# A layer's normalised tokens are transposed in f32 instead of bf16

## The chip, the cores and the metric

The kernel runs on one Trainium2 chip, on 8 cores, each with its own 1024 of the 8192 tokens. The metric is the device time of the slowest core, in microseconds. TensorE is called PE here, ScalarE ACT, VectorE DVE, GpSimd POOL and SyncE SP, as in the profile.

## The reference

One transformer layer, post-norm, in f32, on x of shape (1, 8192, 2048):

```python
y = layernorm(x + attention(x))      # windows of 512, 32 heads of 64, DoG bias, sinks; then @ Wo
base   = y @ weight.T
probs  = softmax(y @ router_w.T)     # 8 experts, the best 2, renormalised
Ax     = y @ lora_A                  # 8 experts of rank 16
out    = layernorm(y + base + 2.0 * (Ax * w_dense) @ lora_B)
```

## The kernel before

Each core has 1024 tokens of its own (eight tiles of 128) and 512 of the window ahead. All matmuls take bf16 operands and sum in f32 in PSUM. The kernel has three stages.

**Attention** (until about 641 us): 16 pairs of heads, with the projections K, Q and V woven in. The result lies transposed in `AT`, 16 blocks of 1024 columns, one block per 128 features.

**Output projection and first norm** (until about 735 us): `wo_group(t, oc)` (L567) is 16 matmuls of 512 columns for tile t and column group oc of four. `add_chunk` (L585) adds the bank to the f32 tile `R1[t]` on DVE (L588) and takes statistics (L594). After a tile's fourth group `norm1` (L610) runs: the aggregate on DVE (L600), two one-column steps on ACT (L602, L605), and the normalisation of the whole tile in place on DVE (L613). `R1[t]` then holds y in f32, which is needed again as the residual.

**Router, FFN and second norm** (the rest): these matmuls need y with the features on the partitions. So y is cast to bf16 (`y_cast`, L619, on ACT, L620, into one of two buffers `YB`), and transposed by PE, 128x128 at a time, into one PSUM bank (`y_transpose`, L625, transposes at L627): eight blocks fill the bank as bf16, and ACT copies the 1024 columns into `AT` (L631), over the attention results of the same tile. That is two halves per tile, 16 in all. `psT` and `psV` are two views, bf16 and f32, of that one bank, so every fill waits for the last copy out of it (`psT_free`). `scx_transpose` (L669) uses the same bank, with a copy on ACT (L674).

`router(t)` is 16 matmuls of 136 columns (L644), then a chain of small steps on DVE with one on ACT (L658). `ffn_main(t, oc)` (L677) is 16 matmuls of 512 columns (L681), `ffn_low` (L687) one more (L689), followed by `add_chunk`, and after a tile's fourth column group by `norm2` (L698): two small ACT steps and then half a tile normalised on ACT (L711) and half on DVE (L715), and the output DMA on SP.

The order is written out by hand, and each engine runs its queue in order. Tiles 0 to 3 are finished first. While PE does the output projection of tiles 4 to 7 (16 groups), the eight halves of tiles 0 to 3 are put behind the groups 3 to 10, one each. Then come routers 0 to 3 and the first FFN groups. The halves of tiles 4 to 7 come one ahead of a loop over the remaining FFN groups of tiles 0 to 3, and one behind each of its rounds 0 to 6, with routers 4 to 7 behind rounds 1, 3, 5 and 7. `norm2(0)` is issued in round 6, ahead of that round's half. The lines of this order:

```python
for idx, (t, oc) in enumerate(rest):
    ffn_low(t, oc, *ffn_main(t, oc))
    if idx < 7:
        y_transpose(4 + (idx + 1) // 2, (idx + 1) % 2)
    if idx in (1, 3, 5, 7):
        router(4 + idx // 2)
    if idx >= 8:
        scx_transpose(idx - 4)
```

The functions that the diff touches:

Of the kernel before, what the change touches and what calls it, by code (L numbers as in the profile page):

```python
# [10 lines left out]
ACT = mybir.ActivationFunctionType  # L11

NCORES = 8
DM = 2048
# [18 lines left out]
class Plan:  # L33
# [9 lines left out]
    def put(self, eng, fn, after=(), mark=False, dma=False):  # L43
        after = [t for t in after if t is not None]
        signal = None
        if dma:
            ring = DMA_RING[eng]
            sem = ring[self.turn[eng] % len(ring)]
            self.turn[eng] += 1
            if self.value[sem]:  # L50
                after.append((sem, self.value[sem]))
            self.value[sem] += 16
            signal = (sem, 16)
        elif mark:
            sem = ENGINE_SEM[eng]
            self.value[sem] += 1
            signal = (sem, 1)
        waits = []
        for s, v in after:
            if eng == "T" and s == "sT":  # L60
                continue
            if self.waited[eng].get(s, 0) < v:
                self.waited[eng][s] = v
                waits.append((s, v))
        self.queue[eng].append((fn, waits, signal))
        return (signal[0], self.value[signal[0]]) if signal else None
# [45 lines left out]
def build_program(nc):  # L112
# [21 lines left out]
    def take(n):  # L134
        off = top[0]
        top[0] += (n + 15) // 16 * 16
        assert top[0] <= NB, top[0]
        return off

    XT = [take(8192) for _ in range(3)]  # L140
    AT = take(16384)
# [16 lines left out]
    IDB = take(128)  # L158
# [8 lines left out]
    R1 = [WV[0], WK[0], WV[1], WK[1]] + [LATE1 + 4096 * t for t in range(4)]  # L167
    WT = [LATE1 + 16384, WO0, XT[0], XT[1]]
    ART = LATE1 + 16384 + 8192
    BTT = ART + 2176  # L170
    YB = [BTT + 2048, BTT + 4096]
    SCX = [YB[1] + 2048 + 128 * k for k in range(4)]
    SCT = [SCX[3] + 128 + 128 * k for k in range(8)]
    RTS = [SCT[7] + 128 + 128 * k for k in range(2)]
    assert LATE0 + 16384 <= LATE1 and RTS[1] + 128 <= LATE2

    def b(off, *dims, row=0, rows=128):
        return bass.AP(sb, row * NB + off, [[NB, rows]] + [list(d) for d in dims])

    def f(off, *dims, row=0, rows=128):  # L180
        return bass.AP(sf, row * NF + off // 2, [[NF, rows]] + [list(d) for d in dims])
# [3 lines left out]
    psV = ctx.enter_context(nc.psum_tensor("psT", [128, 512], F32))  # L185
    psT = psV.bitcast(BF16)
# [3 lines left out]
    def p(t, off, *dims, row=0, rows=128):  # L190
        pitch = 1024 if t is psT else 1536 if t is psS[0] or t is psS[1] else 512
        return bass.AP(t, row * pitch + off, [[pitch, rows]] + [list(d) for d in dims])

    plan = Plan()
    put = plan.put

    def load_cast(dst, src, row0, cols, width, after=(), c0=0):
        return put("G", lambda g: g.dma_start(  # L198
            out=b(dst, [1, width]),
            in_=bass.AP(src, row0 * cols + c0, [[cols, 128], [1, width]])),  # L200
            after=after, dma=True)
# [40 lines left out]
    def fill_zero(g):  # L242
# [4 lines left out]
    t_id = put("G", lambda g: g.affine_select(  # L247
        b(IDB, [1, 128]), b(IDB, [1, 128]), [[-1, 128]], ALU.is_equal, regs["zero"],
        base=0, channel_multiplier=1), after=[t_i0], mark=True)
# [15 lines left out]
    def col(k, n=1, step=1):  # L265
        return f(DGP + 2 * k, [step, n], rows=32)

    def vop(fn, *after):
        return put("V", fn, after=after, mark=True)

    def sop(fn, *after):
        return put("S", fn, after=after, mark=True)
# [8 lines left out]
    t = vop(lambda v: v.tensor_scalar_mul(az, z, -1.0), t_dog)  # L281
    t = vop(lambda v: v.tensor_tensor(az, az, z, ALU.min), t)
    t = sop(lambda s: s.activation(ez, az, ACT.Exp), t)
    t = vop(lambda v: v.tensor_scalar_add(dz, ez, 1.0), t)
    tl = sop(lambda s: s.activation(lz, dz, ACT.Ln), t)
    t = vop(lambda v: v.tensor_scalar_add(dz, dz, -1.0), t, tl)
    t = vop(lambda v: v.tensor_single_scalar(eq, dz, 0.0, ALU.is_equal), t)
    t = vop(lambda v: v.tensor_tensor(dz, dz, eq, ALU.add), t)
    t = vop(lambda v: v.tensor_tensor(lz, lz, eq, ALU.add), t, tl)
    t = vop(lambda v: v.reciprocal(dz, dz), t)  # L290
    t = vop(lambda v: v.tensor_tensor(lz, lz, dz, ALU.mult), t)
    t = vop(lambda v: v.tensor_tensor(lz, lz, ez, ALU.mult), t)
    t = vop(lambda v: v.scalar_tensor_tensor(out=sp, in0=z, scalar=0.0, in1=lz,
                                             op0=ALU.max, op1=ALU.add), t)
    t = vop(lambda v: v.tensor_scalar_mul(sp, sp, SQ2), t)
    t = vop(lambda v: v.reciprocal(ac, sp), t)
# [7 lines left out]
    def row(off, c0=0, n=GW):  # L304
        return f(off + 2 * c0, [1, n], rows=32)
# [6 lines left out]
    t = vop(lambda v: v.tensor_scalar(row(GG), row(TA), na1, ncc, ALU.mult, ALU.add),  # L312
            t1, t_n1, t_n2)
    t = vop(lambda v: v.scalar_tensor_tensor(out=row(GG), in0=row(TU), scalar=col(3),
                                             in1=row(GG), op0=ALU.mult, op1=ALU.add), t, t2)
    t = vop(lambda v: v.memset(row(GG, 0, 128), BIG), t)
# [48 lines left out]
    def release(k, tok):  # L365
        bank_free[k] = tok
        bank_ready.append(k)
        return tok
# [67 lines left out]
    at_tok = {}  # L436
# [84 lines left out]
    psT_free = [None]  # L521
# [36 lines left out]
    ln_tok = {}  # L558
# [46 lines left out]
        return put("S", lambda s: s.activation(f(ls + 64, [1, 1]), f(ls + 66, [1, 1]), ACT.Exp,  # L605
                                               scale=-0.5), after=[l], mark=True)

    yb_tok, yb_free = {}, {0: None, 1: None}

    def norm1(t):  # L610
        ls = LNS[t]
        rs = ln_scales(t)
        ln_tok[t] = r_tok[t] = put("V", lambda v: v.tensor_scalar(  # L613
            f(R1[t], [1, DM]), f(R1[t], [1, DM]), f(ls + 60, [1, 1]), f(ls + 64, [1, 1]),
            ALU.subtract, ALU.mult), after=[rs, stat_tok[t]], mark=True)
        if t in (4, 5):
            y_cast(t)

    def y_cast(t):  # L619
        yb_tok[t] = put("S", lambda s: s.activation(b(YB[t % 2], [1, DM]), f(R1[t], [1, DM]),  # L620
                                                    ACT.Copy),
                        after=[ln_tok[t], yb_free[t % 2], late_tok[0]], mark=True)
    yt_tok = {}

    def y_transpose(t, half):  # L625
        for k in range(8):
            tok = put("T", lambda e, k=k: e.transpose(  # L627
                p(psT, k * 128, [1, 128]), b(YB[t % 2] + (half * 8 + k) * 128, [1, 128]),
                b(IDB, [1, 128])), after=[yb_tok[t], psT_free[0], t_id], mark=(k == 7))
        yb_free[t % 2] = tok  # L630
        yt_tok[t] = psT_free[0] = put("S", lambda s: s.activation(  # L631
            b(AT + half * 8 * 1024 + t * 128, [1024, 8], [1, 128]),
            p(psT, 0, [128, 8], [1, 128]), ACT.Copy), after=[tok], mark=True)
        if half == 1 and t + 2 in ln_tok:
            y_cast(t + 2)

    scx_tok, scx_free = {}, dict.fromkeys(range(4))
    sct_tok = {}
# [2 lines left out]
    def router(t):  # L641
        k, bank = next_bank()
        for i in range(NI):
# [21 lines left out]
        scx_tok[t] = release(k, vop(lambda v: v.tensor_tensor(  # L665
            b(SCX[t % 4], [16, 8], [1, 16]), p(tens, off + 8, [16, 8], [1, 16]),
            f(rs + 80, [1, 8], [0, 16]), ALU.mult), w9, scx_free[t % 4]))

    def scx_transpose(t):  # L669
        tok = put("T", lambda e: e.transpose(  # L670
            p(psT, 0, [1, 128]), b(SCX[t % 4], [1, 128]), b(IDB, [1, 128])),
            after=[scx_tok[t], psT_free[0], t_id], mark=True)
# [62 lines left out]
    def wo_unit(t, oc, i0=0, i1=NI):  # L735
        feed.add(lambda k: wo_group(t, oc, i0, i1, k))

    late_tok = [None]
    art_tok, btt_tok = [None], [None]
    t_rep = [None, None]  # L740

# [144 lines left out]
    late = [pv_last[15], at_tok[15, 1], e_tok[U, 0], e_tok[U, 1]]  # L886
# [2 lines left out]
    wt_tok[0] = load_cast(WT[0], wt_in, 0, NI * 512, 8192, after=late)  # L889
    art_tok[0] = load_cast(ART, ar_in, 0, NI * 136, NI * 136, after=late)  # L890
    btt_tok[0] = load_cast(BTT, bt_in, 0, DM, DM, after=late)
    late_tok[0] = at_tok[15, 1]
    for k in range(2):
        t_rep[k] = vop(lambda v, k=k: v.memset(f(RTS[k] + 32, [1, 8]), HUGE), *late)
    feed.drain()

    y_cast(0)
    y_cast(1)
    idx = 0
    for oc in range(4):  # L900
        for t in range(4, 8):
            for w in wo_group(t, oc):
                pass
            idx += 1
            if 3 <= idx < 11:
                y_transpose((idx - 3) // 2, (idx - 3) % 2)
        if oc < 3:
            wt_tok[oc + 1] = load_cast(WT[oc + 1], wt_in, (oc + 1) * 128, NI * 512, 8192,
                                       after=[wo_done[oc]])
    for t in range(4):  # L910
        router(t)
    held = [(t, 0) + ffn_main(t, 0) for t in range(2)]
# [9 lines left out]
    held.append((1, 1) + ffn_main(1, 1))  # L922
    for h in held[2:]:
        ffn_low(*h)
    y_transpose(4, 0)
    rest = [(t, oc) for oc in range(1, 4) for t in range(4)][2:]
    for idx, (t, oc) in enumerate(rest):
        ffn_low(t, oc, *ffn_main(t, oc))
        if idx < 7:
            y_transpose(4 + (idx + 1) // 2, (idx + 1) % 2)  # L930
        if idx in (1, 3, 5, 7):
            router(4 + idx // 2)
        if idx >= 8:
            scx_transpose(idx - 4)
# [75 lines left out]
```

How the kernel before makes its waits and increments, by code:

```python
            def run(eng):  # L70
                for fn, waits, signal in items:
                    for s, v in waits:
                        eng.wait_ge(sems[s], v)
                    ins = fn(eng)
                    if signal is not None:
                        ins.then_inc(sems[signal[0]], signal[1])
# [870 lines left out]
    def finish_all(y):  # L947
        ins = None
        for s in DMA_RING["Y"]:
            if plan.value[s]:
                ins = y.wait_ge(sems[s], plan.value[s])
        return ins
```

## Time and profile before

| what | value |
|---|---|
| median of 3 runs | 874.34 us (873.76 to 876.27) |
| profiled execution: span of the slowest core (core 2) | 876.8 us |
| the same execution: spans of the eight cores | 868.7 to 876.8 us |
| mean granted clock of TensorE, core 2 | 0.981 |
| busy: PE, DVE, ACT, POOL | 814.2, 492.1, 453.1, 123.9 us |

The profile shows one execution, on its slowest core, and gives no time for it beside the spans. Times in rows are microseconds from the start of the span, unless marked ns. A row of the timeline has start, duration, engine, line, operation, and what it writes and reads; brackets give the idle time of the engine before it and what ended that. The end of a matmul is modelled (a matmul's record is longer than what it takes from the queue), so the pitch of PE is read from starts. PEld is PE's weight load, PEclk the share of 2.4 GHz that was granted.

### The profile page before, as it was taken

The numbers are of one execution on the slowest core, as the hardware profiler recorded it, in microseconds if no ns is written. First come the engines' busy times: TensorE is split into PE (matmuls) and PEld (weight loads), VectorE is DVE, ScalarE is ACT, GpSimd is POOL, SyncE is SP. The second block draws the span as 40 slices with busy tenths as digits, with TensorE's granted clock in tenths as the row PEclk, the third lists the DMA queues.
The fourth block names the chain that finished last, engine by engine and source line by source line (L and its number), as shares of the span: only waits on it lengthen the run. The fifth ranks groups of instructions, "written<-read, shape, count | busy, mean of one in ns | idle before, by whom it ended". The sixth has DMA issues, their size and how long they took to land.

```text
span 876.8 us, 17337 instructions; the slowest of 8 cores (868.7 to 876.8 us)
## 1 busy us (share of the span) xinstructions
PE 814.2 (93%) x5556; PEld 462.1 (53%) x5637; DVE 492.1 (56%) x1276; ACT 453.1 (52%) x993; POOL 123.9 (14%) x233
## 2 busy tenths in 40 slices
PE   3599999979999999999999999998799999998995
PEld 1345565656656647656556566563344445454443
DVE  2026666646666666666666666656565436546443
ACT  2145676746767667676777676765400512134101
POOL 7001302302122031030130114002000000000000
PEclk9889999999999999999999999999799999999998
DMA  9999999797697697797898869739939465003212
GB/s 125 161 168 146 90 137 140 84 141 112 86 173 115 88 158 93 129 151 97 129 114 130 139 130 175 118 74 166 191 84 220 106 121 97 1 1 145 96 49 96
DMA packets 150857, 104.72 MB, mean 119 GB/s; under 512 B 115024, under 2 KB 138576, under 8 KB 149232
## 3 DMA queue, kind: packets, MB, share of 16 engines
q0 software_dynamic: 32544, 53.52, 41.0%
q1 hardware_dynamic: 118224, 50.08, 33.0%
q8 instruction: 47, 0.77, 0.4%
q14 instruction: 42, 0.34, 0.2%
HBM read 117.53 MB, written 8.49 MB: 144 GB/s over the span
## 4 chain that ended last, share of the span: by engine, by line
PE 80%; DMA 6%; DVE 4%; issue 4%; ACT 3%; POOL 1%; SPq 1%; DVEq 0%; ACTq 0%; POOLq 0%
PE psS L379 11%; PE psS L681 10%; PE psS L410 9%; PE psP L410 8%; PE psS L562 8%; PE psP L392 8%; PE psP L379 6%; PE psS L447 5%; PE psT L542 4%; DMA sb<-xt 4%; PE psT L516 4%; PE psS L392 3%; PE psP L562 2%; DMA sb<-sb 2%; ACT sb L492 1%
## 5 line engine op out<-in xcount | busy, mean ns | idle before, releaser
L462 DVE CUSTOM_DVE_ANT_0 sb<-psS,sb 128x640 f32<-128x640 f32 x256 | 218.7, 882 | 170.5 <-PE psS L447 141.4
L492 ACT ACTIVATE sb<-sb 128x641 bf16<-128x641 f32 x256 | 212.3, 830 | 114.9 <-DVE sb L462 107.5
L379 PE MATMUL psS<-sb 128*128 128x512 bf16 x480 | 115.6, 383 | 3.0 <-DMA sb<-wk 1.5
L681 PE MATMUL psS<-sb 128*128 128x512 bf16 (+1 forms) x437 | 98.3, 375 | 0.6
L504 DVE TENSOR_SCALAR sb<-sb 128x640 bf16<-128x640 bf16 x256 | 88.8, 388 | 14.1 <-DVE sb L500 0.5
L410 PE MATMUL psP<-sb 128*128 128x256 bf16 x736 | 86.9, 273 | 0.1
L562 PE MATMUL psS<-sb 128*128 128x512 bf16 x376 | 86.4, 379 | 0.5
L410 PE MATMUL psS<-sb 128*128 128x256 bf16 x736 | 85.4, 273 | 0.0
L392 PE MATMUL psP<-sb 128*128 128x512 bf16 x347 | 81.1, 379 | 2.1 <-issue 1.4
L338 ACT ACTIVATE sb<-sb 128x512 f32<-128x512 f32 (+2 forms) x192 | 76.2, 470 | 6.4 <-DMA sb<-gscr 6.4
L379 PE MATMUL psP<-sb 128*128 128x512 bf16 x257 | 64.7, 387 | 15.2 <-DMA sb<-xt 14.7
L588 DVE TENSOR_TENSOR sb<-psS,sb 128x512 f32<-128x512 f32 (+1 forms) x56 | 38.2, 683 | 70.3 <-PE psS L689 32.8
L410 PEld LDWEIGHTS psS<-sb 128*128 128x128 bf16 x736 | 71.6, 98 | 11.5
L410 PEld LDWEIGHTS psP<-sb 128*128 128x128 bf16 x736 | 69.7, 98 | 14.2 <-issue 6.5
L379 PEld LDWEIGHTS psS<-sb 128*128 128x128 bf16 x496 | 47.7, 99 | 52.7 <-issue 4.7
L532 DVE COPY sb<-psT 128x640 bf16<-128x640 bf16 x84 | 41.1, 489 | 52.4 <-PE psT L516 52.4
L681 PEld LDWEIGHTS psS<-sb 128*128 128x128 bf16 x448 | 43.2, 98 | 48.2
L198 POOL DMA_DIRECT2D sb<-wk x58 | 31.3, 570 | 223.4 <-PE psS L379 166.7
L562 PEld LDWEIGHTS psS<-sb 128*128 128x128 bf16 x386 | 37.0, 98 | 41.6
L392 PEld LDWEIGHTS psP<-sb 128*128 128x128 bf16 x368 | 34.0, 98 | 43.6 <-issue 6.1
L602 ACT ACTIVATE sb<-sb 128x1 f32<-128x1 f32 x16 | 4.7, 292 | 101.1 <-DVE sb L600 101.1
L516 PE MATMUL psT<-sb 128*128 128x128 bf16 x460 | 41.0, 220 | 11.5 <-DVE sb L504 8.8
(111 smaller groups left out, 816.8 us busy)
## 6 DMA issues: line engine op xcount, KB each, us to landing
sb<-gscr SPq DMA_DIRECT2D x32, 320.0 KB, 9.4
sb<-wt POOLq DMA_DIRECT2D x4, 2048.0 KB, 14.8
sb<-wv POOLq DMA_DIRECT2D x56, 128.0 KB, 7.8
sb<-wk POOLq DMA_DIRECT2D x56, 128.0 KB, 9.9
sb<-wq POOLq DMA_DIRECT2D x56, 128.0 KB, 10.1
y<-sb SPq DMA_DIRECT2D x14, 512.0 KB, 3.3
sb<-xt POOLq DMA_DIRECT2D x12, 512.0 KB, 39.7
sb<-wo POOLq DMA_DIRECT2D x12, 512.0 KB, 23.1
```

The lines of the kernel that those rows point to most:

```text
L338: tok = put("S", lambda e, dst=dst, src=src, fn=fn, bias=bias: e.activation(dst, src, fn, bias=bias), after=after + [bias_tok[pr, hh], t_f ...
L379: tok = put("T", lambda t, i=i: t.matmul(bank_ap(bank, [1, 512]), b(WK[pr % 2] + i * 128, [1, 128]), b(XT[blk] + i * 512, [1, 512]), start ...
L392: tok = put("T", lambda t, i=i: t.matmul(bank_ap(bank, [1, 512]), b(WQ[pr % 2] + i * 128, [1, 128]), b(XT[blk + 1] + i * 512, [1, 512]), s ...
L410: tok = put("T", lambda t, i=i, half=half, blk=blk, part=part: t.matmul(p(tens, off + 256 * half, [1, 256]), b(XT[blk] + i * 512 + part * ...
L447: tok = put("T", lambda t, hh=hh, base=base, c0=c0, w=w, tile=tile: t.matmul(p(psS[hh], base + c0, [1, w]), b(QT[pr % 2] + tile * 128, [1, ...
L462: tok = put("V", lambda v: v.tensor_tensor_reduce(out=f(SX[hh], [1, 640]), in0=p(psS[hh], T1 if c % 2 else T0, [1, 640]), in1=f(table, [1, ...
L492: e_tok[u, hh] = put("S", lambda s: s.activation(b(pslot(u, hh), [1, 641]), f(SX[hh], [1, 641]), ACT.Exp, bias=f(st + 4 * hh + 2, [1, 1]), ...
L504: norm_tok[u, hh] = put("V", lambda v, hh=hh, pb=pb: v.tensor_scalar_mul(b(pb, [1, 640]), b(pb, [1, 640]), f(st + 12 + 2 * hh, [1, 1])), a ...
L516: tr_tok[u, hh] = put("T", lambda t, k=k: t.transpose(p(psT, k * 128, [1, 128]), b(pslot(u, hh) + k * 128, [1, 128]), b(IDB, [1, 128])), a ...
L532: tok = put("V", lambda v: v.tensor_copy(dst, src), after=after, mark=True)
L562: return put("T", lambda e: e.matmul(bank_ap(bank, [1, 512]), b(AT + i * 1024 + t * 128, [1, 128]), b(WO[oc] + i * 512, [1, 512]), start=f ...
L681: put("T", lambda e, i=i: e.matmul(bank_ap(bank, [1, w]), b(AT + i * 1024 + t * 128, [1, 128]), b(WT[oc] + i * 512 + c0, [1, w]), start=(i ...
```

## The change

The bf16 copy of y and its two buffers are gone. PE transposes the f32 tile `R1[t]` itself, with an f32 identity (`IDF`), which ACT casts once from the bf16 one after the attention. Four f32 blocks fill the bank, so a tile takes four parts, 32 in all, each copied out by ACT as 128x512 with a cast to bf16. In the output projection one part follows each group from the third on; the two that are left follow the loop. In the FFN stage two parts stand where one half stood.

```diff
@@ -168,8 +168,8 @@
-    YB = [BTT + 2048, BTT + 4096]
-    SCX = [YB[1] + 2048 + 128 * k for k in range(4)]
+    IDF = BTT + 2048
+    SCX = [IDF + 256 + 128 * k for k in range(4)]
@@ -605,34 +605,23 @@
-        if t in (4, 5):
-            y_cast(t)
-
-    def y_cast(t):
-        yb_tok[t] = put("S", lambda s: s.activation(b(YB[t % 2], [1, DM]), f(R1[t], [1, DM]),
-                                                    ACT.Copy),
-                        after=[ln_tok[t], yb_free[t % 2], late_tok[0]], mark=True)
+
     yt_tok = {}
 
-    def y_transpose(t, half):
-        for k in range(8):
+    def y_transpose(t, part):
+        for k in range(4):
             tok = put("T", lambda e, k=k: e.transpose(
-                p(psT, k * 128, [1, 128]), b(YB[t % 2] + (half * 8 + k) * 128, [1, 128]),
-                b(IDB, [1, 128])), after=[yb_tok[t], psT_free[0], t_id], mark=(k == 7))
-        yb_free[t % 2] = tok
+                p(psV, k * 128, [1, 128]), f(R1[t] + (part * 4 + k) * 256, [1, 128]),
+                f(IDF, [1, 128])), after=[ln_tok[t], psT_free[0], idf_tok[0]], mark=(k == 3))
         yt_tok[t] = psT_free[0] = put("S", lambda s: s.activation(
-            b(AT + half * 8 * 1024 + t * 128, [1024, 8], [1, 128]),
-            p(psT, 0, [128, 8], [1, 128]), ACT.Copy), after=[tok], mark=True)
-        if half == 1 and t + 2 in ln_tok:
-            y_cast(t + 2)
+            b(AT + part * 4 * 1024 + t * 128, [1024, 4], [1, 128]),
+            p(psV, 0, [128, 4], [1, 128]), ACT.Copy), after=[tok], mark=True)
@@ -889,24 +877,26 @@
-    late_tok[0] = at_tok[15, 1]
+    idf_tok = [put("S", lambda s: s.activation(f(IDF, [1, 128]), b(IDB, [1, 128]), ACT.Copy),
+                   after=late, mark=True)]
...
-    y_cast(0)
-    y_cast(1)
+    parts = [(t, part) for t in range(4) for part in range(4)]
     idx = 0
     for oc in range(4):
         for t in range(4, 8):
             for w in wo_group(t, oc):
                 pass
             idx += 1
-            if 3 <= idx < 11:
-                y_transpose((idx - 3) // 2, (idx - 3) % 2)
+            if idx >= 3:
+                y_transpose(*parts.pop(0))
...
+    for t, part in parts:
+        y_transpose(t, part)
     for t in range(4):
         router(t)
@@ -922,12 +912,15 @@
-    y_transpose(4, 0)
+    parts = [(t, part) for t in range(4, 8) for part in range(4)]
+    y_transpose(*parts.pop(0))
+    y_transpose(*parts.pop(0))
     rest = [(t, oc) for oc in range(1, 4) for t in range(4)][2:]
     for idx, (t, oc) in enumerate(rest):
         ffn_low(t, oc, *ffn_main(t, oc))
         if idx < 7:
-            y_transpose(4 + (idx + 1) // 2, (idx + 1) % 2)
+            y_transpose(*parts.pop(0))
+            y_transpose(*parts.pop(0))
```

## Rows read from the trace of the kernel before

**Rows 1.** The page: span, and busy time of PE with its share.

```profile
span 876.8 us, 17337 instructions; the slowest of 8 cores (868.7 to 876.8 us)
PE 814.2 (93%) x5556; PEld 462.1 (53%) x5637; DVE 492.1 (56%) x1276; ACT 453.1 (52%) x993; POOL 123.9 (14%) x233
```

**Rows 2.** Busy time by stretch: length, engines, PEclk, DMA share, GB/s.

```profile
683.60:734.70 51.10, 50.84 (x280) 25.10 (x284) 22.43 (x33) 16.66 (x18) 1.59 (x3) 1.00 0.65 124
734.70:759.00 24.30, 23.67 (x158) 12.85 (x159) 13.91 (x57) 3.15 (x13) 0.00 (x0) 1.00 0.00 1
759.00:800.00 41.00, 39.41 (x272) 21.89 (x277) 22.84 (x65) 14.60 (x17) 0.00 (x0) 1.00 0.04 17
```

**Rows 3.** Groups of instructions by form from 690 us on: busy us, mean ns.

```profile
L631 ACT ACTIVATE sb<-psT 128x1024 bf16<-128x1024 bf16 x15 | 15.3, 1022 | 35.7 <-PE psT L627 35.7
L620 ACT ACTIVATE sb<-sb 128x2048 bf16<-128x2048 f32 x6 | 11.4, 1905 | 3.1 <-DVE sb L613 3.1
L627 PE MATMUL psT<-sb 128*128 128x128 bf16 x120 | 9.1, 219 | 0.0
L627 PEld LDWEIGHTS psT<-sb 128*128 128x128 bf16 x120 | 8.0, 98 | 3.5
```

**Rows 4.** The timeline at one half's transposes in the FFN stage.

```profile
761.63 0.61 PE L627 MATMUL psT<-sb 128*128 128x128 bf16 x8
...
762.08 2.11 PE L681 MATMUL psS<-sb 128*128 128x512 bf16 x9
762.34 1.02 ACT L631 ACTIVATE sb<-psT 128x1024 bf16<-128x1024 bf16 x1 [4.49 <-PE psT L627]
```

**Rows 5.** Line L551, the attention's copy out of the same bank: min/median/max ns.

```profile
L551 ACT ACTIVATE sb<-psT x32: 597/597/597, 89.8 to 648.0; 128x512 bf16<-128x512 f32 x32
```

**Rows 6.** The timeline of round 6, with the last half and router 7.

```profile
793.28 0.61 PE L627 MATMUL psT<-sb 128*128 128x128 bf16 x8
...
793.73 3.62 PE L681 MATMUL psS<-sb 128*128 128x512 bf16 x16
...
797.18 0.38 PE L689 MATMUL psS<-sb 128*128 128x512 bf16 x1
...
797.59 1.00 ACT L631 ACTIVATE sb<-psT 128x1024 bf16<-128x1024 bf16 x1
...
798.85 1.11 PE L644 MATMUL psS<-sb 128*128 128x136 bf16 x16 [1.29 <-ACT sb L631]
```

**Rows 7.** The timeline at the second small transpose of the FFN stage.

```profile
749.20 0.30 ACT L658 ACTIVATE sb<-sb 128x8 f32<-128x8 f32 x1 [2.31 <-DVE sb L655]
749.41 0.26 ACT L674 ACTIVATE sb<-psT 128x128 bf16<-128x128 bf16 x1
...
749.81 0.22 PE L670 MATMUL psT<-sb 128*128 128x128 bf16 x1 [0.52 <-ACT sb L674]
```

**Rows 8.** The timeline of the output projection: add behind transposes, and tile 4's norm.

```profile
690.36 0.61 PE L627 MATMUL psT<-sb 128*128 128x128 bf16 x8
690.70 0.69 DVE L588 TENSOR_TENSOR sb<-psS,sb 128x512 f32<-128x512 f32 x1 [2.41 <-PE psS L562]
...
724.83 0.69 DVE L588 TENSOR_TENSOR sb<-psS,sb 128x512 f32<-128x512 f32 x1 [1.96 <-PE psS L562]
...
727.17 0.20 ACT L605 ACTIVATE sb<-sb 128x1 f32<-128x1 f32 x1
```

**Rows 9.** PE's restart after an idle, and stretches: length, PE busy, PEclk, DMA.

```profile
187.42 2.01 PE L542 MATMUL psT<-sb 128*64 128x512 bf16 x16 [4.34 <-DMA sb<-sb]
...
187.00:188.00 1.00, 0.58 (x6) 0.91 1.03 379
190.00:191.00 1.00, 1.00 (x9) 0.50 2.19 151
191.00:192.00 1.00, 1.00 (x10) 0.89 0.19 33
619.00:622.00 3.00, 0.88 (x10) 0.88 1.03 298
```

More of the change, by code:

```diff
@@ L606, in ln_scales @@
                                                scale=-0.5), after=[l], mark=True)
-    yb_tok, yb_free = {}, {0: None, 1: None}
     def norm1(t):
@@ L736, in wo_unit @@
         feed.add(lambda k: wo_group(t, oc, i0, i1, k))
-    late_tok = [None]
     art_tok, btt_tok = [None], [None]
```

## The prediction

> **What bounds the kernel now.** I read the page first. TensorE (PE) is busy 93% of the span of 876.8 us [rows 1]. The busy time by stage comes next, because a share of the whole span says little about the 115 us in which the change acts. In the attention-output stage PE is busy 50.84 of 51.10 us, in the router and first FFN groups 23.67 of 24.30, and in the second transposing stretch 39.41 of 41.00, all at granted clock 1.00 [rows 2]. PE has no slack there: whatever is added to its queue, or makes it wait, moves the end. ScalarE (ACT) has plenty: busy 16.66, 3.15 and 14.60 us of the same stretches.
>
> The groups of instructions then say what the transposing costs [rows 3]. The casts to bf16 take 1.905 us each, eight in all (six in this window), and the copies out of the bank 1.022 us each, sixteen in all. Both are ACT's. The list of who waited for whom names one wait behind a copy, 1.29 us, and none behind a cast. What the change removes is hidden today.
>
> **Part 1: the casts go.** 8 x 1.905 = 15.2 us of ACT work, worth nothing on PE by itself; the matmuls of other tiles cover it. The one extra cast, of the identity, sits behind waits that already ended. The read of the f32 tile by the transposes needs no new wait: the normalised tile is due long before.
>
> **Part 2: 128 transposes in f32.** Eight bf16 transposes start at 761.63 and the next matmul at 762.08 [rows 4], so one costs PE 0.056 us, though its record lasts 0.219 and its weight load's 0.098 [rows 3]. The pitch of 0.056 is possible only because loads run under other matmuls. No f32 instruction of TensorE is in the trace. Below, I bound the price by the bf16 pitch, 0.056 (nothing added; a faster f32 transpose has no reason). Above, by four passes, each with an open load: 4 x (0.056 + 0.098) = 0.616, which is +71.7 us over 128. I take one pass with the load no longer hidden, 0.056 + 0.098 = 0.154: the operation moves blocks and multiplies nothing, and an f32 block is twice the bytes through the same path. That is 128 x 0.098 = **+12.5 us**.
>
> By the Trainium skill (page "TensorE: Matmul & The Clock Gate", section "Weight-path perf modes — Fast Weight Load (FWL) and DoubleRow") the fast load is off for FP32, and its section on LDWEIGHTS gives columns / 1.2 GHz, 107 ns. An open load of that length would make this term an estimated 13.7 us in place of 12.5; no run here shows it yet.
>
> **Part 3: one bank, filled 32 times instead of 16.** All transposes go through one bank, and the next part may start only when ACT has emptied it. The new copy is 128x512 from f32 to bf16; the nearest row is the attention copy out of the same bank, 0.597 us [rows 5]. Where a group of 16 matmuls (3.45 us, 793.73 to 797.18) [rows 6] lies between two parts, the copy is hidden. Where two parts stand back to back, PE waits: from the next PE start to the copy's start 0.26 us (762.08 to 762.34) [rows 4], copy 0.60, and from a copy's end to PE's restart 0.14 to 0.26, take 0.20 [rows 6, 7]: 1.06 us. Everything behind it on PE's queue, which is in order, waits too.
>
> - Second stretch: eight such pairs, one ahead of the loop and one in each of rounds 0 to 6. Seven are plain: 7 x 1.06 = **+7.4 us**.
> - Round 6 is different. There the second layer norm of tile 0 is queued on ACT ahead of the copies, and it waits for DVE. Today the transposes start at 793.28 and their copy only at 797.59, behind that norm [rows 6]. Nobody cares for 3.5 us, since a whole group of matmuls follows. After the change the second part waits for that copy: 4.31 + 0.60 + 0.20 = 5.11 after the first part's start, less its own 4 x 0.154 = 0.62: **+4.5 us**.
> - End of the first stretch: 16 parts at one per group from the third group on leave two over, which follow the fourteenth at once. The fourteenth's copy is queued behind the layer norm of tile 7: DVE's add starts at 724.83 and ACT's second small step ends at 727.37, 2.54 us, in the same chain of tile 4 [rows 8]. The add of a tile's last group starts 0.34 us after the transposes behind that group (690.36 to 690.70). So the copy starts at 0.34 + 2.54 + 0.10 = 2.98, ends at 3.58 and PE is back at 3.78, less 0.62 of its own: 3.2 us; the next part adds 1.06. Together **+4.2 us**.
>
> What goes: the 1.29 us wait of router 7 for its copy, since it moves into round 6's stall [rows 6]; and the 0.52 us of a small transpose at 749.81, caused by an ACT step held up by DVE's router chain [rows 7], which gets a lead when PE starts the routers late. **-1.8 us**.
>
> **Part 4: the clock.** PE restarted at 187.42 after 4.34 us of idle. The granted clock was 0.91 over the slice from 187, 0.50 in that from 190, and came back in that from 191 [rows 9]: it stood at 0.50 from about 187.8 to 191.2, some 3.4 us at 1.2 GHz, of which half, 1.7 us, is lost. Between 619 and 622 it began to fall (0.88 over that slice) with PE busy 0.88 of 3.00 us and no long idle [rows 9]. The two long stalls of part 3 look like these: 2 x 1.7 = **+3.4 us** (ends: 0 and twice that). The 1.06 us stalls have 3.45 us groups round them and cost no clock.
>
> Other queues: POOL's loads of the next FFN columns wait for the last matmul of a column group and slide with PE; SP's output stores wait for the second norm and slide too. DVE gets nothing new. The tail after the last matmul is untouched.
>
> **Sum:** 12.5 + 7.4 + 4.5 + 4.2 - 1.8 + 3.4 = +30.2 us. The profiled execution has a span of 876.8 us on the slowest core, and the view of cores 868.7 to 876.8; no other time of it is known, and the median of the runs, 874.34, lies 2.5 us below. I add the sum to the median: **904.5 us**.
>
> **Rivals.**
>
> *The f32 pitch is hidden, 0.056 to 0.098 us.* For it: the loads of bf16 are wholly hidden [rows 4]. Against: twice the bytes. Then part 2 is 0 to 5.4 us, the stalls keep their size, and the time is 889 to 898 us. Without clock losses, 7.4 + 4.9 + 4.6 - 1.8 = 15.1 gives 889.4.
>
> *Four passes.* A data path narrower than f32 would send the block through in pieces. Four passes with one load, 4 x 0.056 + 0.098 = 0.322, add 34 us and give 926; four passes with four loads give 874.3 + 71.7 + 17.7 = 964 us less some 3 us, since the longer transposes cover part of two stalls: about 961. For: nothing in the trace shows that one pass carries 32 bits. Against: nothing is summed.
>
> The Trainium skill speaks on both sides: "FP8 and Floating Point Precision", section "TensorE Precision Notes", has true FP32 in four passes, while the Terms of "TensorE: Matmul & The Clock Gate" call transpose mode four times faster for FP32 on trn2. The first would make it this rival, the second my forecast.
>
> *Not slower: the casts were holding up the copies.* ACT in order, and a cast of 1.905 us ahead of a copy, could delay a bank. If the f32 transposes cost as bf16 and the copies came in time, only the 1.8 us gone would remain: 872.5 us. It decides only if a back-to-back pair costs under 1.8 / 10 = 0.18 us, where the copy alone is 0.597 [rows 5]. Against it too: PE never waited behind a cast.
>
> *The change does not do what it says:* if the f32 transposes were carried out as plain multiplications, it would be the four-pass case.
>
> **Chances.** Forecast (one pass, load open, 0.10 to 0.22 us) 0.62; hidden 0.13; four passes 0.22, about half of it up to 936; not slower 0.03. The range goes from the hidden case's lower end, 888, to 936, which takes in the forecast's own bounds (0.22 us per transpose: 913, plus 3 for stalls and clock) and four passes with one load. It leaves out some 0.11 above and a few hundredths below. A measurement of this kernel tells about 0.3% (2.6 us) from no change: faster 0.02, same 0.01, slower 0.97.
>
> **What would show it.** The start of one part's four transposes to the next PE instruction: 0.62 us if right, 0.22 if hidden, 1.3 to 2.5 if four passes. Idle of PE before the transposes, released by the copy at ACT: nine or so of about 1.06, one of 3.2 at the end of the first stretch, one of 4.5 in round 6; copies of 0.60 us, 32 of them; no 1.905 us casts. Clock under 1.00 behind the two long stalls, and nowhere else after 641. All before 683 and after 800 as long as before. If the pairs show no idle, or the end of the kernel moves less than the stalls add up to, the account of PE as the bound is wrong.

## The result and the profile after

The changed kernel takes 904.03 us (median of 4 runs), the kernel before beside it 874.05 us: ratio 1.0322, 95% interval 1.0293 to 1.035, slower. The prediction was 904.5 us. One of the four runs (1047.75 us) fell in a slower state of the chip, as some runs of the kernels below did: medians are of all runs, ratios and intervals of the others alone.

The page of the changed kernel, and its groups of transposes and copies from 683 us on (lines have moved: the transposes are L619, the copy L622, the FFN matmuls L670 and L678, the small transpose L659, its copy L663):

```profile
span 899.9 us, 17457 instructions; the slowest of 8 cores (894.3 to 899.9 us)
PE 830.0 (92%) x5637; PEld 470.6 (52%) x5637; DVE 492.7 (55%) x1276; ACT 441.6 (49%) x1002; POOL 123.6 (14%) x233
```

```profile
L619 PE MATMUL psT<-sb 128*128 128x128 f32 x124 | 19.8, 285 | 14.0 <-ACT sb L622 14.0
L622 ACT ACTIVATE sb<-psT 128x512 bf16<-128x512 f32 x31 | 18.4, 594 | 63.6 <-PE psT L619 63.6
L619 PEld LDWEIGHTS psT<-sb 128*128 128x128 f32 x124 | 15.3, 145 | 20.3 <-issue 16.3
```

Against [rows 1, 3], ACT lost 11.5 us of work and PE gained 14.0 us of idle before its transposes (idle by the brackets of the rows; below it is read from start to start). Who waited for whom from 660 us on, PE alone (us in total, times, longest):

```profile
PE psT L619 <- ACT sb L622: 14.0, 10, 4.4
PE psT L659 <- ACT sb L663: 2.3, 1, 2.3
```

The spans of the two profiled executions differ by only 23.1 us, because the slowest core of the kernel before entered the stage 4.9 to 8.1 us behind its other cores (its first transposes at 686.46, the others' at 678.4 to 681.6). A better ruler is the **stage time**: on each core, the time from the start of the first transposes of y to the start of the last matmul. It holds all of the change, and it is nearly the same on all cores: 180.7 to 180.8 us before, 207.6 to 209.4 after, median 208.4. That is +27.7 us. The whole kernel's ratio, 3.22% of 874.05, is +28.1 us (interval 25.6 to 30.6) and agrees. The medians differ by 30.0, with the run of 1047.75 us among the four.

PE's timeline of the changed kernel shows the pieces. One part between two groups, in the output projection:

```profile
685.28 0.60 PE L619 MATMUL psT<-sb 128*128 128x128 f32 x4
685.71 3.62 PE L562 MATMUL psS<-sb 128*128 128x512 bf16 x16
```

Four transposes take 0.43 to 0.44 us, so one takes **0.109 us** (0.87 for eight in runs 5 and 6), where bf16 took 0.056 [rows 4]. One of the seven plain pairs, and round 6:

```profile
765.81 0.60 PE L619 MATMUL psT<-sb 128*128 128x128 f32 x4
767.25 0.63 PE L619 MATMUL psT<-sb 128*128 128x128 f32 x4 [0.84 <-ACT sb L622]
...
807.65 0.60 PE L619 MATMUL psT<-sb 128*128 128x128 f32 x4
812.68 0.66 PE L619 MATMUL psT<-sb 128*128 128x128 f32 x4 [4.43 <-ACT sb L622]
813.14 5.30 PE L670 MATMUL psS<-sb 128*128 128x512 bf16 x16
```

From start to start 1.44 us, of which 0.43 is work: 1.01 us lost. (The idle in brackets, 0.84, is counted from the modelled end of the last record, so it is shorter.) In round 6 it is 5.03 - 0.43 = 4.60 us, and the group behind it takes 5.14 us (to 818.28) where 3.45 is normal: the clock. The end of the output projection, and the second small transpose of tiles 4 to 7:

```profile
731.96 0.60 PE L619 MATMUL psT<-sb 128*128 128x128 f32 x4
735.42 1.09 PE L619 MATMUL psT<-sb 128*128 128x128 f32 x4 [2.86 <-ACT sb L622]
737.34 1.09 PE L619 MATMUL psT<-sb 128*128 128x128 f32 x4 [0.84 <-ACT sb L622]
738.22 5.51 PE L633 MATMUL psS<-sb 128*128 128x136 bf16 x64
743.57 3.62 PE L670 MATMUL psS<-sb 128*128 128x512 bf16 x16
...
826.62 0.38 PE L678 MATMUL psS<-sb 128*128 128x512 bf16 x1
829.26 0.22 PE L659 MATMUL psT<-sb 128*128 128x128 bf16 x1 [2.26 <-ACT sb L663]
829.39 5.30 PE L670 MATMUL psS<-sb 128*128 128x512 bf16 x16
```

The last two lines had no place in the prediction: before, that small transpose waited 0.82 us at full clock. These are the two small transposes that waited in the kernel before, on its core 4:

```profile
738.19 3.62 PE L681 MATMUL psS<-sb 128*128 128x512 bf16 x16
742.34 0.22 PE L670 MATMUL psT<-sb 128*128 128x128 bf16 x1 [0.54 <-ACT sb L674]
...
799.50 0.38 PE L689 MATMUL psS<-sb 128*128 128x512 bf16 x1
800.71 0.22 PE L670 MATMUL psT<-sb 128*128 128x128 bf16 x1 [0.82 <-ACT sb L674]
```

From start to start the first lost 4.15 - 3.45 = 0.70 us and the second 1.21 - 0.22 = 0.99; router 7's wait of 1.29 lost 1.67 - 0.22 = 1.45 [rows 6]. In the changed kernel the second lost 2.64 - 0.22 = 2.42.

The granted clock of the changed kernel's core 4 (length, PE busy, PEld, DVE, ACT, POOL, PEclk, DMA):

```profile
738.00:741.00 3.00, 3.00 (x28) 2.94 (x27) 0.44 (x4) 0.60 (x1) 0.00 (x0) 0.50 0.00 0
814.00:816.00 2.00, 2.00 (x6) 0.74 (x5) 0.00 (x0) 0.03 (x1) 0.00 (x0) 0.50 0.68 268
831.00:833.00 2.00, 2.00 (x6) 0.76 (x5) 0.78 (x2) 1.40 (x2) 0.00 (x0) 0.50 0.59 234
```

Three falls to 0.50 (1.2 GHz), one with each of the three long waits, at its end or just behind it (2.86, 4.43 and 2.26 us). The first lasted 6.8 us on five cores, core 4 among them, and 3.4 us on cores 1, 6 and 7; the second lasted 6.8 us on core 5 alone; all others lasted 3.4. That is the spread of the stage times: 207.6 to 207.7 us on cores 1, 6 and 7, 209.4 on core 5. The balance of core 4:

| term | predicted | read in the trace |
|---|---|---|
| f32 transposes, 128 | +12.5 | 128 x 0.053 = +6.8 |
| seven plain pairs | +7.4 | 7 x 1.01 = +7.1 |
| round 6 | +4.5 | +4.6 |
| two parts at the end of the projection | +4.2 | 3.03 + 1.04 = +4.1 |
| clock | +3.4 | 2.4 + 1.7 + 1.7 = +5.8 |
| second small transpose | 0 | 2.42 - 0.99 = +1.4 |
| waits gone | -1.8 | 1.45 + 0.70: -2.2 |
| sum | +30.2 | +27.6 (stage time: +27.7) |

The first 2.4 of the clock are 0.9 on the last two parts (0.88 us each for 0.43) and 1.5 on the routers (5.35 us for 3.8).

### The profile page after: what moved, and what is told of

Read it like the earlier page. It is cut to its first block, busy times and chain, and to the rows that moved or that the text cites. A ratio compares the mean times of both kernels' runs of the same rounds, so it can differ in the third digit from the quotient of the medians.

```text
span 899.9 us, 17457 instructions; the slowest of 8 cores (894.3 to 899.9 us)
## 1 busy us (share of the span) xinstructions
PE 830.0 (92%) x5637; PEld 470.6 (52%) x5637; DVE 492.7 (55%) x1276; ACT 441.6 (49%) x1002; POOL 123.6 (14%) x233
## 4 chain that ended last, share of the span: by engine, by line
PE 81%; DMA 6%; DVE 5%; ACT 3%; issue 3%; POOL 1%; SPq 0%; DVEq 0%; ACTq 0%; POOLq 0%
PE psS L379 10%; PE psS L670 10%; PE psS L410 9%; PE psP L392 8%; PE psS L562 8%; PE psP L410 8%; PE psP L379 6%; PE psS L447 4%; PE psT L542 4%; DMA sb<-xt 4%; PE psT L516 4%; PE psS L392 3%; PE psP L562 2%; DMA sb<-sb 2%; PE psP L670 2%
## 5 line engine op out<-in xcount | busy, mean ns | idle before, releaser
L379 PE MATMUL psS<-sb 128*128 128x512 bf16 x496 | 119.1, 383 | 1.9 <-DMA sb<-wk 1.6
L670 PE MATMUL psS<-sb 128*128 128x512 bf16 (+1 forms) x448 | 102.8, 384 | 0.0
L562 PE MATMUL psS<-sb 128*128 128x512 bf16 x386 | 87.7, 379 | 0.0
L392 PE MATMUL psP<-sb 128*128 128x512 bf16 x368 | 83.8, 380 | 0.0
L379 PE MATMUL psP<-sb 128*128 128x512 bf16 x272 | 66.8, 387 | 16.9 <-DMA sb<-xt 16.9
L410 PEld LDWEIGHTS psS<-sb 128*128 128x128 bf16 x736 | 71.6, 98 | 11.5
L410 PEld LDWEIGHTS psP<-sb 128*128 128x128 bf16 x736 | 69.6, 98 | 13.7 <-issue 6.3
L670 PEld LDWEIGHTS psS<-sb 128*128 128x128 bf16 x448 | 44.3, 100 | 50.9 <-issue 4.4
L622 ACT ACTIVATE sb<-psT 128x512 bf16<-128x512 f32 x32 | 19.0, 594 | 70.6 <-PE psT L619 70.6
```

Of the source, the lines that this page charges most:

```text
L379: tok = put("T", lambda t, i=i: t.matmul(bank_ap(bank, [1, 512]), b(WK[pr % 2] + i * 128, [1, 128]), b(XT[blk] + i * 512, [1, 512]), start ...
L392: tok = put("T", lambda t, i=i: t.matmul(bank_ap(bank, [1, 512]), b(WQ[pr % 2] + i * 128, [1, 128]), b(XT[blk + 1] + i * 512, [1, 512]), s ...
L410: tok = put("T", lambda t, i=i, half=half, blk=blk, part=part: t.matmul(p(tens, off + 256 * half, [1, 256]), b(XT[blk] + i * 512 + part * ...
L562: return put("T", lambda e: e.matmul(bank_ap(bank, [1, 512]), b(AT + i * 1024 + t * 128, [1, 128]), b(WO[oc] + i * 512, [1, 512]), start=f ...
L670: put("T", lambda e, i=i: e.matmul(bank_ap(bank, [1, w]), b(AT + i * 1024 + t * 128, [1, 128]), b(WT[oc] + i * 512 + c0, [1, w]), start=(i ...
```

## The experiments

Times are medians of the kernels' own runs; the kernel before ran beside each (873.69 us for runs 1 to 4, 874.45 for 7 and 9). Stage times are from the profiled execution, all eight cores.

**1. The schedule without the f32.** The kernel before, with casts and bf16, but four blocks to a part in the places of the changed kernel:

```diff
-    def y_transpose(t, half):
-        for k in range(8):
+    def y_transpose(t, part):
+        for k in range(4):
...
-                p(psT, k * 128, [1, 128]), b(YB[t % 2] + (half * 8 + k) * 128, [1, 128]),
+                p(psT, k * 128, [1, 128]), b(YB[t % 2] + (part * 4 + k) * 128, [1, 128]),
```

The casts of tiles 4 and 5 are issued when their buffer is free, and the calls are those of the changed kernel.

> The schedule of the change alone: bf16 casts and bf16 transposes stay, but four blocks to a part, 32 parts, in the places of the changed kernel. Theory (waits for the one bank make most of the loss, the f32 pitch of 0.108 against 0.056 us only 128 x 0.052 = 6.7 us): 897 to 898.5 us, some 23 us over the kernel before, PE idle before transposes about 1.0 us seven times, one of about 3.2 us and one of about 4.6 us, and the clock falls behind the long ones. Rival (the f32 transposes make most of the loss, the waits would vanish with them): under 885 us.

Measured: 893.42 us, ratio 1.0225 (1.0207 to 1.0243); stage 201.4 to 202.0, median 201.6 us. PE's waits and round 6 (lines are shifted: L625 transposes, L629 copies):

```profile
PE psT L625 <- ACT sb L629: 14.9, 10, 4.6
PE psT L668 <- ACT sb L672: 2.3, 1, 2.3
```

```profile
799.18 0.39 PE L625 MATMUL psT<-sb 128*128 128x128 bf16 x4
804.22 0.38 PE L625 MATMUL psT<-sb 128*128 128x128 bf16 x4 [4.65 <-ACT sb L629]
804.44 5.30 PE L679 MATMUL psS<-sb 128*128 128x512 bf16 x16
```

All the waits are there without one f32 transpose: +20.9 us of stage time. The step to the changed kernel is 208.4 - 201.6 = 6.8 us, as 128 x 0.053 says. The total came out 4 us below the range expected. The +23 us expected is what the 30.0 us of the medians leave without the pitch; the 27.7 of the stage leave 21.0, and 20.9 was read. The rival is out.

**2. The f32 without the shared bank.** The changed kernel, each part in the next of the seven rotating banks:

```diff
     def y_transpose(t, part):
+        kb, bank = next_bank()
...
-                p(psV, k * 128, [1, 128]), f(R1[t] + (part * 4 + k) * 256, [1, 128]),
-                f(IDF, [1, 128])), after=[ln_tok[t], psT_free[0], idf_tok[0]], mark=(k == 3))
+                p(bank[0], bank[1] + k * 128, [1, 128]), f(R1[t] + (part * 4 + k) * 256, [1, 128]),
+                f(IDF, [1, 128])), after=[ln_tok[t], bank_free[kb], idf_tok[0]], mark=(k == 3))
```

The copy reads that bank and releases it.

> The changed kernel with f32 transposes, but every part takes the next of the seven rotating banks instead of the one shared bank. Theory: no PE wait before transposes, no clock loss; what stays is 6.7 us of pitch plus about 1.3 us each where router 3 and router 7 now meet copies not yet done (the second was 1.29 us in the kernel before as well): 881 to 883 us. Rival (the waits come from ACT being late in any case, and show up at the routers instead): 890 us or more.

Measured: 879.85 us, ratio 1.006 (1.004 to 1.008); stage 187.1 us on all cores. PE's waits from 640 us on:

```profile
PE psT L660 <- ACT sb L664: 1.3, 1, 1.3
PE psS L634 <- ACT sb L623: 0.8, 1, 0.8
PE psP L634 <- DVE sb L642: 0.2, 1, 0.2
```

With ACT's work unchanged, ten waits are gone, the clock no longer falls, and 21.3 of the 27.7 us are gone with them. What was short was neither ACT's time nor TensorE's, but the bank. The total lies below the 881 to 883 us expected: router 3 did not wait, and router 7 for 0.8 us only. A small transpose waited 1.3 us, which the expectation did not have.

**3. The copies ahead of the second norm.** The changed kernel with

```diff
-        ffn_low(t, oc, *ffn_main(t, oc))
+        main = ffn_main(t, oc)
         if idx < 7:
             y_transpose(*parts.pop(0))
             y_transpose(*parts.pop(0))
+        ffn_low(t, oc, *main)
```

> The changed kernel, with each round's two parts ahead of its last small matmul, so that in round 6 the two copies stand in front of the second norm of tile 0 on ACT. Theory: the 4.4 us stall of round 6 becomes a plain 1.0 us pair and takes its clock loss of 1.7 us with it: 5 us less than the changed kernel, 898 to 899 us; the later wait of 2.26 us at a small transpose stays. Rival (ACT would be late there whatever is queued in front): within 1 us of the changed kernel, 903 to 904 us.

Measured: 895.31 us, ratio 1.0243 (1.0226 to 1.026); stage 203.5 us on three cores and 201.5 to 201.8 on five. Round 6 is now a pair like the others:

```profile
807.47 0.60 PE L619 MATMUL psT<-sb 128*128 128x128 f32 x4
808.91 0.63 PE L619 MATMUL psT<-sb 128*128 128x128 f32 x4 [0.84 <-ACT sb L622]
```

The stall was ACT's order: the same copies, issued one matmul earlier, do not stand behind the norm. The two levels of stage time are the clock. On core 1 the group behind the 2.25 us wait takes 5.30 us by its record, on core 4 it takes 3.61 us behind the same wait; 4.9 us saved with the fall, 6.8 without. The total lies 3 us below the 898 to 899 us expected. That range took 5 us off the changed kernel's 904.03; how much of the miss is this start and how much the fall that five cores did not have, is not separated.

**4. Is router 7's old wait worth anything?** The same edit in the kernel before, with its one half per round.

> The kernel before with its half in each round moved ahead of the last small matmul: router 7's wait of 1.29 us for the copy goes. Theory (that wait only covered a later one: DVE's chain of router 7 and the second norms set the pace, so PE then waits about 2.2 in place of 0.82 us at the second small transpose of the tiles 4 to 7, and the clock may fall there for another 1.7 us): 873.9 to 875.8 us, not faster. Rival (the 1.29 us is a plain gain): 872.7 us.

Measured: 875.55 us over 12 runs, ratio 1.0014 (0.9998 to 1.003), not faster; stage 182.3 us on seven cores, 180.65 on one. PE's timeline on core 1, then on core 6:

```profile
799.69 0.38 PE L689 MATMUL psS<-sb 128*128 128x512 bf16 x1
802.33 0.22 PE L670 MATMUL psT<-sb 128*128 128x128 bf16 x1 [2.26 <-ACT sb L674]
802.45 5.30 PE L681 MATMUL psS<-sb 128*128 128x512 bf16 x16
```

```profile
802.08 0.22 PE L670 MATMUL psT<-sb 128*128 128x128 bf16 x1 [2.25 <-ACT sb L674]
802.28 3.61 PE L681 MATMUL psS<-sb 128*128 128x512 bf16 x16
```

The wait of 1.29 us is gone, and the small transpose waits 2.26 us in place of 0.82: given back whole (from start to start 1.45 us gone, 2.42 in place of 0.99). Core 6, whose clock did not fall, is 0.1 us better than before; the others lose 1.6 us on top. This is the third loss of the changed kernel, made without any f32.

**5 and 6. What an f32 transpose costs.** Extra transposes ahead of those of a part, overwritten by it; R rows and C columns by tile:

```diff
     def y_transpose(t, part):
+        for k in range(8 if t in (1, 2, 3) else 0):
+            c, r = {1: (64, 128), 2: (128, 64), 3: (128, 128)}[t]
+            put("T", lambda e, k=k, c=c, r=r: e.transpose(
+                p(psV, k % 4 * 128, [1, r], rows=c),
+                f(R1[t] + (part * 4 + k % 4) * 256, [1, c], rows=r),
+                f(IDF, [1, r], rows=r)), after=[ln_tok[t], psT_free[0], idf_tok[0]])
```

> The changed kernel with eight more f32 transposes ahead of each part of tiles 1, 2 and 3, whose result the part's own four overwrite: for tile 1 blocks of 128 rows and 64 columns, for tile 2 of 64 rows and 128 columns, for tile 3 whole ones. Theory A (the weight load of 128 columns and the pass of 128 columns run one after the other, 128 + 128 array cycles = 0.107 us): 0.080 us per transpose for tiles 1 and 2, 0.108 for tile 3. Rival B (the load alone is slow, 0.107 us, and hides the pass): one of the two half forms falls to 0.056, the other, with the load still whole, stays at 0.108. Rival C (the pass of f32 is half as fast, the load hidden): the same the other way round: the form with the pass halved falls to 0.056. The sum over 96 more transposes per theory A is 32 x (0.080 + 0.080 + 0.108) = 8.6 us, so about 912 us.

The second of these runs has `{1: (64, 64), 2: (32, 128), 3: (128, 32)}`, and no DMA transposes in the attention.

> As the run with extra transposes, with other shapes, and with the attention's transposes all on TensorE (only the pitch in the later stage is read): for tile 1 eight blocks of 64 rows and 64 columns ahead of each part, for tile 2 of 128 rows and 32 columns, for tile 3 of 32 rows and 128 columns. Theory C (an f32 pass takes two array cycles for each row of the block, 128 rows 0.107 us whatever the load; for few rows the load of the columns, some 0.080 us for 128 of them, is the floor): tile 1 about 0.056, tile 2 0.109, tile 3 0.080. Theory A (load and pass one after the other, one cycle per row and column): 0.056, 0.067 and 0.067. If tile 1 stays at 0.080, the floor is not the load of the columns.

Measured on PE's timeline. The first run took 908.3 us as a whole (a single run; about 912 expected), its stage 215.3 us (median of the cores), 6.8 over the changed kernel for 32 x (0.109 + 0.080 + 0.109) = 9.5 us more work. At the projection's end the longer parts cover 0.9 us of the wait (idle 1.96 us in place of 2.86), and behind it the clock fell on one core of eight only. The form of a line is rows*columns of the load, which is the block, then partitions x columns of what streams through, the identity; it has as many columns as the block has rows. The first run, then the second:

```profile
697.45 1.04 PE L620 MATMUL psT<-sb 128*64 128x128 f32 x8
698.32 0.60 PE L625 MATMUL psT<-sb 128*128 128x128 f32 x4
...
716.60 0.71 PE L620 MATMUL psT<-sb 64*128 64x64 f32 x8
716.71 0.41 PE L620 MATMUL psT<-sb 64*128 64x64 f32 x4
717.02 0.29 PE L620 MATMUL psT<-sb 64*128 64x64 f32 x2
717.24 0.66 PE L625 MATMUL psT<-sb 128*128 128x128 f32 x4
```

```profile
842.67 0.63 PE L612 MATMUL psT<-sb 64*64 64x64 f32 x8
842.76 0.38 PE L612 MATMUL psT<-sb 64*64 64x64 f32 x4
843.04 0.27 PE L612 MATMUL psT<-sb 64*64 64x64 f32 x2
843.24 0.66 PE L617 MATMUL psT<-sb 128*128 128x128 f32 x4
...
861.00 1.04 PE L612 MATMUL psT<-sb 128*32 128x128 f32 x8
861.87 0.60 PE L617 MATMUL psT<-sb 128*128 128x128 f32 x4
```

The rows x4 and x2 are narrow cuts of the timeline through the same eight: they begin with the second and with the seventh. Five steps lie between, 0.28 / 5 = 0.056 us for 64x64 and 0.31 / 5 = 0.062 for 64 rows and 128 columns; for 32 rows it is 880.23 to 880.54, 0.062 too.

| rows of the block | columns | us per transpose, next to its like | mean of eight, with the step to the next form |
|---|---|---|---|
| 128 | 128, 64, 32 | 0.109, 0.109, 0.109 | 0.109, 0.109, 0.109 |
| 64 | 128, 64 | 0.062, 0.056 | 0.080, 0.071 |
| 32 | 128 | 0.062 | 0.076 |

With 128 rows the load may shrink to a quarter (its record from 140 to 97 ns) and the pitch stays: the load is hidden as for bf16, and the pass through the array is what takes 0.109 us, some 260 cycles of 2.4 GHz. With half the rows and 64 columns it takes 0.056, which fits two cycles for each row, (0.109 - 0.056) / 64 = 0.83 ns. Theory A, which has the kind of sum that the prediction took, is out; so is B, as the form with half the load stays at 0.109. Theory C holds: with half the rows the first run falls to 0.062, and 64x64 takes the 0.056 us that it gives. Its floor for few rows is there too, but at 0.062 us and not at 0.080: that is the pitch with 128 columns, alike for 64 and for 32 rows. The 0.080, from which the second expectation was made, is a mean that holds the steps from one form to another: the first of the eight takes 0.08 to 0.11 us, and the last before a whole block 0.15. Why these steps are long stays open. So does whether a whole block is one pass at half rate or two at full rate; no run here separates them.

**7. The third loss, taken out.** The changed kernel with the eight small transposes in rotating banks:

```diff
     def scx_transpose(t):
+        kb, (tens, off) = next_bank()
+        pitch = 1024 if tens is psP else 3072
+        dst = bass.AP(bf_view[kb], 2 * off, [[pitch, 128], [1, 128]])
...
-            p(psT, 0, [1, 128]), b(SCX[t % 4], [1, 128]), b(IDB, [1, 128])),
-            after=[scx_tok[t], psT_free[0], t_id], mark=True)
+            dst, b(SCX[t % 4], [1, 128]), b(IDB, [1, 128])),
+            after=[scx_tok[t], bank_free[kb], t_id], mark=True)
```

> The changed kernel, with each of the eight small transposes (L659) in the next rotating bank, so that none waits for the copy of the one before. Theory (the 2.26 us wait of the second small transpose of tiles 4 to 7 and the clock at 0.50 behind it are a third, separate loss of 2.26 + 1.7 us): about 4 us less than the changed kernel, 898 to 901 us, and the group of 16 matmuls behind the second small transpose takes 3.45 us again in place of 5.14. Rival (the delay only moves on, to the next small transpose or to the last matmul of tile 4): within 1.5 us of the changed kernel.

Measured: 901.5 us, ratio 1.0292 (1.0262 to 1.0321); stage median 204.4 us, 4.0 below the changed kernel's 208.4. The second small transpose and its group:

```profile
829.09 0.22 PE L663 MATMUL psP<-sb 128*128 128x128 bf16 x1
829.15 3.62 PE L674 MATMUL psS<-sb 128*128 128x512 bf16 x15
```

The loss was separate, and of the size expected (2.26 + 1.7). It shows in the stage time; the intervals of the two totals overlap. The median lies just over the 898 to 901 us expected, the ratio gives 900.0.

**8. The f32 with no waits at all.** The changed kernel with the edits of 2, 3 and 7 together.

> The changed kernel (f32 transposes) with all three edits: every part and every small transpose in a rotating bank, and each round's two parts ahead of its last small matmul. Beside that the attention stage transposes all its probabilities on TensorE in place of the share that went by DMA, so the attention is longer, and only the time from the first transposes of y to the last matmul is read. Theory (the f32 instruction itself costs 128 x 0.052 = 6.7 us and nothing else of the change costs anything once no one waits for a bank): that stage takes 177.3 + 6.7 = 184.0 us, up to 184.9 if router 3 still meets its copy 0.8 us early. Rival (f32 transposes also slow their neighbours or drop the clock): 186 us or more for that stage.

Measured: stage 184.6 us on all eight cores (the total, 1024.09 us, is that of the longer attention). PE's only wait in the stage:

```profile
PE psP L627 <- DVE sb L635: 0.2, 1, 0.2
```

That is 7.2 us over the bf16 kernel of the next run: 6.8 the pitch and 0.4 this wait, read from start to start. The neighbours run as before and the clock stays at 1.00 on all cores. The 15.2 us of casts that only the bf16 kernel has on ACT do not show.

**9. A version that beats both.** The kernel before (bf16, casts, halves) with the edits of 3 and 7.

> The kernel before (bf16, casts, halves) with two edits: in each round the half stands ahead of the last small matmul, and the eight small transposes take rotating banks. Theory: the waits of 0.54, 1.29 and 0.82 us go and, unlike with the first edit alone, nothing is late next, since the small transposes no longer wait for copies held up by the second norms: 2.6 us less than the kernel before, 871.1 us, ratio 0.997. Rival (DVE's chain or a bank not yet free takes their place): 873 to 874 us.

Measured: 872.68 us over 12 runs, ratio to the kernel before beside it 0.9971 (0.9955 to 0.9987); stage 177.4 us on all cores, 3.3 below 180.7. The ratio gives 2.5 us of the 2.6 expected, 0.3% of the kernel. No wait of PE is left from 640 us on. From start to start the three waits were 0.70 + 1.45 + 0.99 = 3.1 us, and the last of them left 0.15 us behind it (800.71 to the next group at 800.92, where 0.06 is usual), which makes the 3.3. Edit 3 alone gave nothing (run 4), since the small transpose took its wait over; the edit of 7 was not run by itself in this kernel.

## Why the prediction was right, and where it was not

*Bound by PE*: right. The stage grew by what was put on PE's queue or made it wait; 15.2 us of casts taken from ACT bought nothing.

*Part 2, the f32 transposes*: the sizing failed. The step was "one pass with the load no longer hidden, 0.056 + 0.098". But the load stayed hidden (runs 5 and 6), and it was the pass that took twice as long: 0.109 us, +6.8 and not +12.5. The start of a part to the next instruction of PE was to be 0.62 us, and was 0.43. That 0.109 lies within the forecast's 0.10 to 0.22 us is luck: the band was drawn for an open load. The hidden rival had the load right, and its ceiling of 0.098 just missed.

Neither reading of the Trainium skill gives the number. Four passes, which "FP8 and Floating Point Precision" has for true FP32 (section "TensorE Precision Notes"), would be 4 x 0.056 = 0.224 us, and the transpose takes half of that. That transpose mode is four times faster for FP32 (Terms of "TensorE: Matmul & The Clock Gate") points the right way, but no run has an f32 matmul outside that mode to compare with. The 13.7 us that I estimated from the Trainium skill's load time of 107 ns ("TensorE: Matmul & The Clock Gate", its section on LDWEIGHTS) fell with the open load.

*Part 3, the shared bank*: right in all three places and in size, 16.1 predicted, 15.8 read. Run 2 removes all ten waits, run 3 the long one of round 6 alone.

*"What goes"*: the 1.29 us did go, as said, but I booked it as a gain without asking what was late next. In the changed kernel the first small transpose is done at 823.12, but ACT copies it only at 828.86, behind its half of a second norm (827.72), which had waited for DVE. PE's pause had only let that work catch up. Without it the next small transpose waits 1.4 us more (run 4), and in rotating banks it does not wait (runs 7 and 9). That, and the fall of the clock behind it, are 3.1 us that the sum lacked.

*Part 4, the clock*: the two places and the price of 1.7 us each were right within a little; the first cost 2.4 on core 4, where it lasted 6.8 us and the two transposing parts and the routers ran at 1.2 GHz. The third place, behind the second small transpose, was missing; the prediction had the clock fall nowhere else, and all as long as before after 800 us.

So 904.5 against 904.0 is closer than the reasoning was, and partly luck. The stage sum was 2.5 us too high: 5.7 too much for the transposes, 1.4 + 2.4 too little for the wait and the clock, and 0.6 too much in the other terms. The rest of the closeness is in the measured median: 874.05 us times the ratio gives 902.2. (The range's lower end of 888 us was meant as that of the hidden case, whose own sum is 889.)

## What to carry to other kernels

A buffer that is filled in smaller pieces is waited for more often, so count how many fills stand back to back with no work between, and look at what is queued on the emptying engine ahead of each copy; here more banks took away 21.3 of 27.7 us with no engine faster (run 2). When a wait goes, follow the chain behind it to the next instruction that needs the same engine before booking the gain. Where TensorE was the bound, 15.2 us saved on ScalarE paid nothing, and a pause of 2.25 us on TensorE cost another 1.7 us in clock on most cores.

## What the runs showed of the hardware

- A whole f32 transpose of 128x128 takes 0.109 us of TensorE's queue, a bf16 one 0.056, and the f32 weight load is hidden although its record is longer (145 ns on average in the changed kernel, against 98). At the granted clock of 0.50 the f32 one takes 0.22 us (0.88 for four).
- An f32 transpose costs by the rows of the block: 0.109 us with 128 rows for 128, 64 and 32 columns, 0.056 for 64x64. With 128 columns and 64 or 32 rows it stays at 0.062 (runs 5 and 6).
- The clock falls core by core and not always. Behind the same wait of 2.25 us it fell on all eight cores (the changed kernel, runs 1 and 6), on seven (runs 4 and 5), and on three (run 3). Behind 1.96 us it fell on one of eight (run 5), behind 2.07 on all eight (run 6). Each time it stood at 0.50 for 3.4 us or more (on core 4 of the changed kernel 6.8, 3.4 and 3.4).
- The idle time in a row's brackets is shorter than what a wait costs, as it is counted from the modelled end of the record before: 1.29 us in brackets were 1.45 from start to start, 0.82 were 0.99.
